# Counting a graph's edges in 25 square buckets instead of 15 wide ones, inside a graph-transformer layer

## The diff under test

Buckets become 125 targets by 125 sources: 25 of them, four to a PSUM bank, in seven banks. The units become (10,000 + 25 x 255) // 256 = 63, the tiles 126. Twelve one-hot slots stand in place of ten. The low halves of the first z projection are no longer subtracted by VectorE: ScalarE writes the negated high halves and GpSimd issues five DMAs that add z to them. In the query stage the first ternary unit of a pair of heads (but the first and last pair) comes between the minimum and the use of the exp. The addresses of tiles in memory move accordingly.

```diff
     QUAD = 4
     assert NT * P == N and ET * P == E
 
-    SPART = (N + 2) // 3
-    NB = NT * 3
+    SPART = P
+    NB = NT * NT
+    PERB = 512 // SPART
+    NCB = (NB + PERB - 1) // PERB
     UT = 2
     USLOTS = UT * 128
     UNITS = (E + NB * (USLOTS - 1)) // USLOTS
...
     NROUTE = ET // BATCH
     NOH = (TILES + BATCH - 1) // BATCH
     RSLOTS = 4
-    OHSLOTS = 10
+    OHSLOTS = 12
     CODE0 = 1024
-    assert CODE0 + P * SPART < 0x7C00 and 2 * SPART <= 512 and NT == 5 and ET % BATCH == 0
+    assert CODE0 + P * SPART < 0x7C00 and NCB <= 7 and NT == 5 and ET % BATCH == 0
     MAGIC = 12582912.0
     NEG = -1.0e38
     NEG_FLOOR = -4.0e37
...
-        count_iota = at("count_iota", [128, SPART, TWO], f16, HOME)
+        count_iota = at("count_iota", [128, 128, TWO], f16, HOME)
-        OH_AT = [o + 5376 * i for o in (AREA + 30720, CNT) for i in range(5)]
+        OH_AT = [o + 4480 * i for o in (AREA + 30720, CNT) for i in range(OHSLOTS // 2)]
...
         @block.gpsimd
         def _(pool):
             pool.memset(zeros[:], 0.0).then_inc(zeros_in, 1)
-            pool.iota(count_iota[:], [[1, SPART], [0, TWO]], base=0, channel_multiplier=0,
+            pool.iota(count_iota[:], [[1, 128], [0, TWO]], base=0, channel_multiplier=0,
                       allow_small_or_imprecise_dtypes=True).then_inc(consts, 1)
             pool.memset(ones[:], 1.0).then_inc(consts, 1)
             pool.memset(ones_h[:], 1.0).then_inc(consts, 1)
...
                                pattern=[[1, P]], channel_multiplier=-1).then_inc(consts, 1)
             pool.iota(unit_no[:], [[0, 1]], base=0, channel_multiplier=1,
                       allow_small_or_imprecise_dtypes=True).then_inc(consts, 1)
-            pool.memset(hops[:, 0:NB - 1:2], float(SPART)).then_inc(consts, 1)
-            pool.memset(hops[:, 1:NB - 1:2], float(512 - SPART)).then_inc(consts, 1)
+            bank_hops = hops[:, :NB - 1].rearrange("p (b q) -> p b q", q=PERB)
+            pool.memset(bank_hops[:, :, :PERB - 1], float(SPART)).then_inc(consts, 1)
+            pool.memset(bank_hops[:, :, PERB - 1:], float(512 - (PERB - 1) * SPART)).then_inc(consts, 1)
             pool.memset(hops[:, NB - 1:NB], 0.0).then_inc(consts, 1)
 
             def lo_quad(q):
...
             lo_quad(0)
             pool.memset(kv_blocks[:], 0.0).then_inc(kv_zero, 1)
             for n in range(DLOW, EARLY):
+                if n == Z_CH * KT:
+                    for nt in range(NT):
+                        pool.wait_ge(z_neg, nt + 1)
+                        pool.dma_start(z_lo[0][:, nt, :], tmp[:, nt, :], accum_op=ALU.add).then_inc(z_lo_in, 16)
                 pool.wait_ge(w_neg, n + 1 - DLOW)
                 pool.dma_start(w_lo[:, n % QUAD, :], weights[n], accum_op=ALU.add).then_inc(lo_in[n % QUAD], 16)
             pool.wait_ge(w_neg, EARLY - DLOW)
...
                 for nt in range(NT):
                     act.wait_ge(bank_free, c * NT + (nt + 1))
                     act.activation(z_hi[c][:, nt, :], sources[:, nt, :], ACT.Copy).then_inc(z_hi_ready, 1)
+                    if c == 0:
+                        act.activation(z_lo[c][:, nt, :], sources[:, nt, :], ACT.Copy, scale=-1.0).then_inc(z_neg, 1)
 
             for k in range(KT - 1):
                 step_split(0, k, k // QUAD + 1)
...
             step_split(1, KT - 1, 4)
 
 
-            for nt in range(NT):
-                act.wait_ge(count_done, nt + 1)
-                act.activation(counts[:, nt, :2 * SPART], ps[:P, nt, :2 * SPART], ACT.Copy).then_inc(count_out, 1)
-            for b in range(3):
-                n = min(2, NT - 2 * b)
-                act.wait_ge(count_done, NT + b + 1)
-                act.activation(counts[:, 2 * b:2 * b + n, 2 * SPART:],
-                               ps[:P, NT + b, :n * SPART].rearrange("p (n s) -> p n s", s=SPART)[:, :, :N - 2 * SPART],
-                               ACT.Copy).then_inc(count_out, 1)
+            all_counts = counts.rearrange("p t n -> p (t n)")
+            for b in range(NCB):
+                lo, hi = b * PERB * SPART, min((b + 1) * PERB, NB) * SPART
+                act.wait_ge(count_done, b + 1)
+                act.activation(all_counts[:, lo:hi], ps[:P, b, :hi - lo], ACT.Copy).then_inc(count_out, 1)
             act.dma_start(alr_late[:, :2, :], bass.AP(a_lr.tensor, CH, [[0, P], [F, 2], [1, F]])).then_inc(alr_late_in, 16)
             act.dma_start(alr_late[:, 2, :], bass.AP(a_lr.tensor, D + CH, [[0, P], [1, F]])).then_inc(alr_late_in, 16)
             split_z(1, z_late)
...
                     act.wait_ge(proj_done, (j * 2 + Z_CH) * NT + (nt + 1))
 
                     act.wait_ge(k_ready, j * NT + (nt + 1))
+                    act.wait_ge(z_lo_in, 16 * NT)
                     act.activation(tmp[:, nt, :], ps[:P, nt, :], ACT.Copy).then_inc(bank_free, 1)
 
             def exp_k(j, nt):
...
             def bucket_codes():
 
                 dve.wait_ge(edge, 4)
-                dve.tensor_scalar(edge_t[:, 4, :], edge_t[:, 2, :], -1.0, 8.0, ALU.mult, ALU.add).then_inc(edge, 1)
-                dve.scalar_tensor_tensor(edge_t[:, 5, :], edge_t[:, 2, :], 2.0, edge_t[:, 3, :],
+                dve.scalar_tensor_tensor(edge_c[:], edge_t[:, 2, :], float(NT), edge_t[:, 3, :],
                                          ALU.mult, ALU.add).then_inc(edge, 1)
 
             def members():
 
+                dve.memset(upto[:, 0:1], 0.0).then_inc(edge, 1)
                 dve.wait_ge(edge, 6)
-                dve.scalar_tensor_tensor(edge_t[:, 6, :], edge_t[:, 3, :], 1.5, edge_t[:, 4, :],
-                                         ALU.is_ge, ALU.mult).then_inc(edge, 1)
-                dve.wait_ge(edge, 7)
-                dve.tensor_tensor(edge_c[:], edge_t[:, 5, :], edge_t[:, 6, :], ALU.add).then_inc(edge, 1)
-                dve.memset(upto[:, 0:1], 0.0).then_inc(edge, 1)
-                dve.wait_ge(edge, 9)
                 dve.wait_ge(buckets_in, NB + 1)
                 dve.tensor_tensor(member.rearrange("p (b e) -> p b e", e=ET), bucket_iota[:],
                                   edge_c.rearrange("p (o e) -> p o e", o=1).broadcast_to([P, NB, ET]),
                                   ALU.is_equal).then_inc(edge, 1)
 
             def row_sums():
-                dve.wait_ge(edge, 10)
+                dve.wait_ge(edge, 7)
 
                 dve.tensor_tensor_scan(upto[:, 1:], member[:], member[:], 0.0, ALU.add, ALU.max).then_inc(edge, 1)
-                dve.wait_ge(edge, 11)
+                dve.wait_ge(edge, 8)
                 dve.tensor_tensor(row_tot[:], upto[:, ET::ET], upto[:, 0:NB * ET:ET], ALU.subtract).then_inc(masks, 1)
 
             def codes():
 
                 dve.tensor_scalar(edge_t[:, 7, :], e_dst, float(SPART), float(CODE0), ALU.mult, ALU.add).then_inc(edge, 1)
-                dve.wait_ge(edge, 12)
+                dve.wait_ge(edge, 9)
                 dve.scalar_tensor_tensor(edge_t[:, 8, :], edge_t[:, 2, :], -float(P * SPART), edge_t[:, 7, :],
                                          ALU.mult, ALU.add).then_inc(edge, 1)
-                dve.wait_ge(edge, 13)
+                dve.wait_ge(edge, 10)
                 dve.scalar_tensor_tensor(edge_t[:, 9, :], edge_t[:, 3, :], -float(SPART), edge_t[:, 8, :],
                                          ALU.mult, ALU.add).then_inc(edge, 1)
-                dve.wait_ge(edge, 14)
+                dve.wait_ge(edge, 11)
                 dve.tensor_tensor(edge_v[:], edge_t[:, 9, :], e_src, ALU.add).then_inc(edge, 1)
 
             def places():
...
 
             def place_sums():
 
-                for i, (n, m) in enumerate([(7, 8), (4, 4), (2, 2)]):
+                for i, (n, m) in enumerate([(12, 13), (6, 7), (3, 4), (2, 2)]):
                     dve.wait_ge(ranked, 9 + i)
                     dve.tensor_tensor(place[:, :n, :], place[:, :n, :], place[:, m:m + n, :], ALU.add).then_inc(ranked, 1)
-                dve.wait_ge(ranked, 12)
+                dve.wait_ge(ranked, 13)
                 dve.tensor_tensor(edge_t[:, 0, :], place[:, 0, :], place[:, 1, :], ALU.add).then_inc(ranked, 1)
-                dve.wait_ge(ranked, 13)
+                dve.wait_ge(ranked, 14)
                 dve.tensor_scalar(edge_t[:, 1, :], edge_t[:, 0, :], 1.0 / 128, 0.5 / 128 - 0.5, ALU.mult, ALU.add).then_inc(ranked, 1)
-                dve.wait_ge(ranked, 14)
+                dve.wait_ge(ranked, 15)
                 dve.tensor_scalar(edge_c[:], edge_t[:, 1, :], MAGIC, MAGIC, ALU.add, ALU.subtract).then_inc(ranked, 1)
-                dve.wait_ge(ranked, 15)
+                dve.wait_ge(ranked, 16)
                 dve.scalar_tensor_tensor(edge_p[:], edge_c[:], -128.0, edge_t[:, 0, :], ALU.mult, ALU.add).then_inc(ranked, 1)
 
             def unit_columns():
...
             weight_lo(6)
             dve.wait_ge(row_t, 2 * NT)
             dve.sem_inc(z_used, NT)
-            dve.wait_ge(edge, 15)
-            dve.wait_ge(ranked, 16)
+            dve.wait_ge(edge, 12)
+            dve.wait_ge(ranked, 17)
```

(51 more changed lines are left out.)

## The program it belongs to

```python
z = jnp.einsum('ni,hif->nhf', h, W)                 # 4 heads of 256
el = jnp.einsum('nhf,hf->nh', z, a_l)
er = jnp.einsum('nhf,hf->nh', z, a_r)
e = jax.nn.leaky_relu(el[src] + er[dst], NEG_SLOPE)
m = jax.ops.segment_max(e, dst, num_segments=N)
ex = jnp.exp(e - m[dst])
s = jax.ops.segment_sum(ex, dst, num_segments=N)
alpha = ex / s[dst]
out = jax.ops.segment_sum(alpha[:, :, None] * z[src], dst, num_segments=N)
...
q = jax.nn.elu(q) + 1.0
k = jax.nn.elu(k) + 1.0
kv = jnp.einsum('bnhd,bnhf->bhdf', k, v)
...
w_scale = jnp.mean(jnp.abs(weight))
q_weight = jnp.sign(weight) * (jnp.abs(weight) > 0.5 * w_scale).astype(weight.dtype)
...
xn = _layernorm(x, axis=-1)
x = x + _L0_gnn_ref(xn, L0_gnn_W, L0_gnn_a_l, L0_gnn_a_r, src, dst) + _L0_mix_ref(xn[None], L0_mix_w_qkv, L0_mix_w_o)[0]
x = x + _L0_ffn_ref(_layernorm(x, axis=-1)[None], L0_ffn_weight, L0_ffn_bias)[0]
```

## The kernel as it stood

| what | value |
|---|---|
| median of three runs | 417.5 us (416.92 to 418.83) |
| the profiled execution, its own time | 417.47 us |
| its span | 415.7 us |
| TensorE matmuls busy | 406.9 us (98%) |
| VectorE busy | 303.5 us (73%) |
| ScalarE busy | 203.5 us (49%) |
| GpSimd busy | 102.3 us (25%) |
| granted TensorE clock, mean | 1.0 |
| TensorE on the chain that ended last | 89% |

### One profiled run, no edit

The page is one execution under the profiler, slowest core; times in us unless marked ns, Lnnn a source line. Parts: engine busy times, 40 slices in busy tenths (PEclk is TensorE's granted clock), DMA queues, the critical chain, the costliest instruction groups (busy, mean ns, idle before and its releaser), DMA issues.

```text
span 415.7 us, 7456 instructions
## 1 busy us (share of the span) xinstructions
PE 406.9 (98%) x2509; PEld 345.7 (83%) x2509; DVE 303.5 (73%) x859; ACT 203.5 (49%) x360; POOL 102.3 (25%) x113
## 2 busy tenths in 40 slices
PE   8989999999999999999999999999999999999996
PEld 5667877898888888888888888999999888888864
DVE  6998979981486899547666994296798477657695
ACT  3755847509466766724667667245434022212531
POOL 4501221201111111112111110468675002221130
PEclk9999999999999999999999999999999999999999
DMA  7973986722754444355736334548764200000025
GB/s 212 271 239 79 313 220 125 151 52 72 159 112 102 103 101 86 67 103 105 148 77 125 82 72 99 133 130 250 223 176 139 67 0 2 1 0 2 0 65 183
DMA packets 26226, 48.27 MB, mean 116 GB/s; under 512 B 3352, under 2 KB 3852, under 8 KB 26198
## 3 DMA queue, kind: packets, MB, share of 16 engines
q1 hardware_dynamic: 19458, 35.72, 29.6%
q0 software_dynamic: 6480, 11.80, 17.7%
q10 hardware_dynamic: 260, 0.38, 0.3%
HBM read 45.33 MB, written 2.56 MB: 115 GB/s over the span
## 4 chain that ended last, share of the span: by engine, by line
PE 89%; DVE 5%; DMA 2%; ACT 1%; issue 1%; SPq 1%; ACTq 0%; DVEq 0%
PE ps L1255 24%; PE ps L1256 24%; PE ps L1257 24%; PE ps L1578 4%; PE ps L1397 3%; PE ps L1376 2%; PE ps L1451 2%; DMA w_raw<-in_weights 2%; PE ps L1434 1%; PE ps L1411 1%; PE ps L1460 1%; PE ps L1281 1%; PE ps L1555 1%; DVE bn L842 1%; SPq L303 1%
## 5 line engine op out<-in xcount | busy, mean ns | idle before, releaser
L1255 PE MATMUL ps<-w_hi,act_hi 128*125 128x512 f32 x240 | 97.8, 408 | 1.2 <-POOL w_lo L381 0.5
L1256 PE MATMUL ps<-w_lo,act_hi 128*125 128x512 f32 x240 | 94.7, 395 | 0.0
L1257 PE MATMUL ps<-w_hi,act_lo 128*125 128x512 f32 x240 | 94.5, 394 | 0.0
L388 POOL DMA_DIRECT2D w_lo<-in_weights x45 | 39.1, 869 | 204.4 <-ACT w_lo L488 204.2
L423 ACT ACTIVATE w_hi<-w_raw 128x512 fp32r<-128x512 f32 x52 | 32.8, 631 | 54.7 <-PE ps L1257 51.2
L1255 PEld LDWEIGHTS ps<-w_hi,act_hi 128*125 128x125 f32 x240 | 44.5, 186 | 12.4 <-POOL w_lo L381 1.3
L1257 PEld LDWEIGHTS ps<-w_hi,act_lo 128*125 128x125 f32 x240 | 44.5, 185 | 11.4
L1256 PEld LDWEIGHTS ps<-w_lo,act_hi 128*125 128x125 f32 x240 | 44.5, 185 | 9.3
L1255 PE MATMUL ps<-act_hi,w_hi 128*128 128x312 f32 (+1 forms) x128 | 39.8, 311 | 0.0
L1256 PE MATMUL ps<-act_lo,w_hi 128*128 128x312 f32 (+1 forms) x128 | 39.1, 306 | 0.0
L1257 PE MATMUL ps<-act_hi,w_lo 128*128 128x312 f32 (+1 forms) x128 | 39.1, 306 | 0.0
(11 more groups left out here) (209 smaller groups left out, 840.2 us busy)
## 6 DMA issues: line engine op xcount, KB each, us to landing
w_raw<-in_weights SPq DMA_DIRECT2D x80, 256.0 KB, 2.9
w_lo<-in_weights POOLq DMA_DIRECT2D x45, 256.0 KB, 4.3
f_raw<-in_ffn_weights SPq DMA_DIRECT2D x20, 256.0 KB, 3.9
f_more<-in_ffn_weights SPq DMA_DIRECT2D x12, 256.0 KB, 6.9
x_sb<-in_x SPq DMA_DIRECT2D x5, 448.0 KB
out<-x_sb SPq DMA_DIRECT2D x9, 224.0 KB
alr_first<-in_a_lr SPq DMA_DIRECT2D x1, 448.0 KB
bias_sb<-in_bias SPq DMA_DIRECT2D x1, 448.0 KB
```

The source lines that it names most:

```text
L388: pool.dma_start(w_lo[:, n % QUAD, :], weights[n], accum_op=ALU.add).then_inc(lo_in[n % QUAD], 16)
L1255: pe.matmul(dst, a[0], b[0], start=first, stop=False)
L1256: pe.matmul(dst, a[0], b[1], start=False, stop=False)
L1257: return pe.matmul(dst, a[1], b[0], start=False, stop=last)
```

## Forecast, written ahead of the run

TensorE, busy 98% of the span, was taken to bound the kernel. The terms -3.0 + 0.6 + 0.7 + 0.4 gave -1.3 us, from 417.5 to 416.2 us, 8 times in 10 between 414.5 and 418.2.

## Measured

Slower: a run takes 0.66% more time than it did.

The changed kernel took 420.74 us (median of 6 runs, 419.82 to 421.48) against 417.27 us for the kernel before in the same comparison (416.75 to 418.83): slower by 3.5 us between the medians; the ratio is 1.0066, 95% interval 1.0047 to 1.0086. The forecast was 416.2 us.

A forecast was written before the change was run, and what follows sets the result against it.

The forecast's parts named there:

- the size of the count: In the count on TensorE: 126 matmuls of 125 columns at about 58 ns take 7.3 us, which removes 3.0 us.
- The way to the other side: In the count: short matmuls with in-loop address loads run no faster than 90 ns, 11.3 us, kernel 420.2 us; slower chance 0.14.
- VectorE's preparation: Ahead of routing: two place operations about 0.4 us more each, halving sums 0.6 us more; TensorE waits about 0.7 us.
- The fifth route tile: In routing: ready at 48.9 us, taken at about 50.4 us; comes some 2.2 us later, so TensorE waits about 0.7 us.
- Wider routing matmuls: In routing on TensorE: 80 matmuls grow from 108 to 126 columns, some 7 ns each, plus 0.6 us.
- The ternary order: In the query stage: one ternary unit moves ahead of the exp result, delaying the output product's split; 0.4 us added.
- z's low halves: In the first z projection: the work goes to ScalarE and the DMA queue, which have room; nothing counted.

## Review

### Why the prediction was wrong

It forecast 416.2 us, 1.3 us less than before; the kernel takes 420.74 us, 3.5 us more than the 417.27 us beside it, and outside the range of 414.5 to 418.2.

**The main cause: address loads between short matmuls.** The prediction took the pace of the count from the routing matmuls, 51 ns at 108 columns, made it 58 ns for 125 columns and the count 7.3 us, a gain of 3.0 us. The routing matmuls write to a fixed place. Those of the count take their address from a register, and from the 29th unit on a load of four addresses stands in TensorE's stream ahead of every eight matmuls. The sequencer, which works through that stream ahead of the matmuls, takes 0.33 us for one load (median in both traces) and 0.88 us from one load to the next, with the eight matmuls and the four address computations between them. Eight matmuls of 125 columns last 0.48 us, less than that. The sequencer was 0.7 us ahead when the loads began; the first load used up most of that, and from the second on the groups start 0.85 to 0.94 us apart. The count took 11.15 us. With the nine loads left out, and with them the address computations of those units, it took 7.60 us, and the kernel 417.53 us, 3.2 us less than the changed one; so each load costs about 0.39 us here (3.55 us over nine), as does the pace (0.88 us less 0.48 us). Under 209 columns eight matmuls last 0.77 us, which is also less than 0.88 us. There the sequencer was 1.7 us ahead when the loads began and still 0.6 us ahead at the last unit: with the seven loads left out of the kernel before, its count took 10.36 us instead of 10.35 us, and the kernel 417.91 us against 417.74 us. The failed step is thus the size of the count: forecast -3.0 us, measured +0.8 us. The figure for the bare matmuls was right, 60 ns for the expected 58. What was left out is the sequencer's work for the addresses.

**The way to the other side named the right part.** The prediction had it, as short matmuls with a register address each that run no faster than 90 ns, at 11.3 us for the count and 420.2 us in all, and gave slower by over 0.5% a chance of 0.14. The pace is not what it said: the first 64 matmuls start 60 ns apart, address in a register and all, and the rest some 110 ns apart. That both make about 11.2 us is partly luck, and so is 420.2 us, whose other additions are mis-sized below. The chain's row, 108 matmuls in 10.35 us without a gap, says nothing about 125 columns. The trace of the kernel before does: seven loads 0.88 us apart, against 0.46 us for eight matmuls of the forecast 58 ns. The profile after names "issue" for most gaps and VectorE's one-hots for the first two; both kinds vanished with the loads.

**VectorE's preparation: right place, too small.** The prediction counted two place operations (0.4 us more each; measured 1.20 us instead of 0.78 us), the sums (0.6 us more; 1.69 us instead of 1.08 us) and the routes, and 0.7 us of it for TensorE. It left out what comes before them. The scan over all buckets took 4.32 us for 2,000 elements and took 2.65 us for 1,200, and membership 1.20 us instead of 0.78 us. The Trainium skill, page "DVE: opcode table, instruction layouts, handler registers and perf-mode slots", section "6. Datapath and trigger behaviour", says that the built-in scan runs at half throughput; the trace agrees that it is slow for its size, and by more than a factor of two: 2.2 ns an element against 0.6 ns for the membership of the same 2,000. While VectorE scans, it doesn't split the activations that TensorE's next step needs: TensorE waited 0.45 us for the totals and 0.30 us for the split behind them, and later 0.33 us for a low half of the weights behind the place operations; before, none of these waits is there. From the last row transposes ahead of the totals (27.53 us before, 28.27 us after) to the first route tile (45.07 and 47.50 us) it took 1.7 us longer; the other 0.7 us of the delay is start-up scatter. With the preparation alone cut back to 15 buckets that stretch was as before, 17.5 us, and the kernel took 418.41 us, 2.3 us less. Part of these 2.3 us is no loss against the kernel before: with the membership short and two small operations fewer than before the change, TensorE also came 0.4 us earlier to those transposes, and the count was 0.4 us shorter. The term was forecast at 0.7 us, and 1.7 us is what the traces show for it.

**The fifth route tile** was the place where the prediction put that wait. It came 4.2 us later than before, not 2.2 us, and still cost TensorE only about 0.2 us: the tile had been 1.5 us early before, and TensorE itself now came some 2.6 us later.

**Wider routing matmuls:** forecast 0.6 us, measured 0.95 us instead of 0.80 us for sixteen, 0.75 us for all 80. About right.

**The ternary order:** forecast at +0.4 us by a later split ahead of the output product. With the old order put back the changed kernel took 420.19 us, ratio 1.0053 (1.0038 to 1.0067) against 1.0066 (1.0047 to 1.0086): the intervals overlap, so the term is neither shown nor excluded. Where it did bite, in the run without the address loads, it was at another matmul: one wait of 1.5 us for a query result, behind a ternary unit that had itself waited for its weights.

**z's low halves:** forecast as free. No wait of TensorE for the five transfers (6.0 us to landing in the median) is in the trace, and the 169 us from the next projection's start on are as long as before. That they could be subtracted by VectorE again at no cost wasn't tried.

**The sum, as measured:** with both costs taken out, the kernel took 415.27 us, 5.5 us less than the changed one and, within the noise, as much as the two gained alone, 3.2 and 2.3 us. Against the kernel before, by the two traces, the count gives 2.7 us without its loads and the loads take back 3.5 us, the preparation takes 1.7 us, routing 0.8 us, and TensorE waits 0.2 us longer for ScalarE to copy the counts out: about 3.5 us slower, as the medians are. The profiled spans are 4.0 us apart, with 0.7 us of start-up scatter in it and 0.4 us the other way in the query stage.

### What to carry to other kernels

A pace read from matmuls with fixed addresses doesn't hold for matmuls that need addresses loaded between them. Compare the sequencer's time from one load to the next (0.88 us here, not the 0.33 us of the load alone) with the time of the matmuls that share it, before and after they get shorter. Where nothing waits, look at how far the sequencer is ahead at the first and at the last load: a lead that shrinks is a cost still hidden. Leaving the loads out of the short version shows the cost in one run. When a change multiplies buckets, scale every operation over all buckets, and the scan first, and ask which other engine's next operand stands behind it in the same queue.

### What the runs showed of the hardware that was not expected

- A load of four addresses into TensorE's registers took its sequencer 0.33 us, and eight matmuls with their addresses and one load 0.88 us. Behind 209 columns seven loads cost nothing (10.35 us for 108 matmuls with them, 10.36 us without) because the sequencer was 1.7 us ahead, a lead that fell to 0.6 us; behind 125 columns a load cost 0.39 us (11.15 us with nine, 7.60 us without).
- Matmuls of 128 x 125 float16, each with a weight load of its own and an address in a register, started 60 ns apart for 126 in a row. The Trainium skill, page "TensorE: Matmul & The Clock Gate", section "Back-to-back issue gap", states about 81 ns as the sustained spacing at 128 columns; the run shows less, and the measurement decides.
- The gaps that the loads made were put down to "issue" or to a one-hot of VectorE; without the loads they vanished with the one-hots unchanged. The name of a releaser is a guess where TensorE's own stream is what holds it up, and the loads themselves stand in the trace among the sequencer's instructions.
